# Transformer block with routed experts: GpSimd's side work in pieces of 512 columns, two rounds apart

## The edit

The joins of a chunk (`o1` and `o2`) are two steps instead of one, and outside the last head they stand two rounds apart, with the scale two rounds behind them. The five multiplications of the fold are five steps, two rounds apart, the one on the bias last. Each widening of 2048 columns becomes four of 512, in the stream two rounds apart, and VectorE's residual waits for the piece that it reads. In the last head the joins keep their rounds.

```diff
             if hh == H - 1 and j < NCH - 1:
-                closing[n + 2] += [("join", NG - 1, j), *(("inverse", NG - 1, j, i) for i in range(TPC))]
+                closing[n + 2] += [("join", NG - 1, j, 0), ("join", NG - 1, j, 1), *(("inverse", NG - 1, j, i) for i in range(TPC))]
                 closing[n + 3].append(("scale", NG - 1, j))
             elif hh % GH == GH - 1 and hh < H - 1:
-                closing[n + 3].append(("join", hh // GH, j))
+                closing[n + 3].append(("join", hh // GH, j, 0))
+                closing[n + 5].append(("join", hh // GH, j, 1))
                 for i in range(TPC):
                     closing[n + 3 + i // 2].append(("inverse", hh // GH, j, i))
-                closing[n + 5].append(("scale", hh // GH, j))
+                closing[n + 7].append(("scale", hh // GH, j))
...
-    closing[NR * (H - 3)].append(("fold",))
-    closing[last - 1].append(("widen", 0))
-    closing[last + 5].append(("widen", 1))
+    for k in range(KT + 1):
+        closing[NR * (H - 3) + 2 * k].append(("fold", k))
+    for t in range(TPC):
+        closing[last - 2 + 2 * t].append(("widen", 0, t))
+        closing[last + 6 + 2 * t].append(("widen", 1, t))
...
-                def widen(j):
+                def widen(j, t):
...
-                    nc.gpsimd.tensor_tensor(xc[:, j % 2], xc[:, j % 2], rows[:, 1:2].broadcast_to([P, TPC, C]), ALU.add).then_inc(xg_ready, 1)
+                    nc.gpsimd.tensor_tensor(xc[:, j % 2, t], xc[:, j % 2, t], rows[:, 1], ALU.add).then_inc(xg_ready, 1)
...
-                        pool.wait_ge(rows_in, ONE + 64 * (b + 1))
-                        nc.gpsimd.tensor_tensor(rows[:, 1], rows[:, 0], rows[:, 1], ALU.mult).then_inc(gabo, 1)
-                        for k in range(KT):
-                            nc.gpsimd.tensor_tensor(wot[:, k], wot[:, k], rows[:, 0], ALU.mult).then_inc(wo_gated, 1)
+                        k = step[1]
+                        if k == KT:
+                            nc.gpsimd.tensor_tensor(rows[:, 1], rows[:, 0], rows[:, 1], ALU.mult).then_inc(gabo, 1)
+                            continue
+                        if k == 0:
+                            pool.wait_ge(rows_in, ONE + 64 * (b + 1))
+                        nc.gpsimd.tensor_tensor(wot[:, k], wot[:, k], rows[:, 0], ALU.mult).then_inc(wo_gated, 1)
...
                     elif step[0] == "widen":
-                        widen(step[1])
+                        for t in range(TPC):
+                            widen(step[1], t)
...
+                    dve.wait_ge(xg_ready, ONE + TPC * ci + t + 1)
                     if t == 0:
-                        dve.wait_ge(xg_ready, ONE + ci + 1)
```

More of the change, by code:

```diff
@@ L239, in routing @@
 def routing():
-    out = [("join", NG - 1, NCH - 1)]
+    out = [("join", NG - 1, NCH - 1, 0), ("join", NG - 1, NCH - 1, 1)]
     for j in range(NCH):
@@ L920, in _ @@
                 nc.gpsimd.memset(part[:, :, :], -3e38).then_inc(ones_set, 1)
-                def widen(j):
-                    if j < 2:
+                def widen(j, t):
+                    if t:
+                        pass
+                    elif j < 2:
                         pool.wait_ge(gabo, ONE + b + 1)
@@ L928, in widen, with join @@
                         pool.wait_ge(c_in[j % 2], ONE + 32 * (b + 1))
-                    nc.gpsimd.tensor_tensor(xc[:, j % 2], xc[:, j % 2], rows[:, 1:2].broadcast_to([P, TPC, C]), ALU.add).then_inc(xg_ready, 1)
-                def join(g, j):
+                    nc.gpsimd.tensor_tensor(xc[:, j % 2, t], xc[:, j % 2, t], rows[:, 1], ALU.add).then_inc(xg_ready, 1)
+                def join(g, j, i):
                     nn = NCH * (GH * g + GH - 1) + j
                     cols = slice(j * CH, (j + 1) * CH)
-                    pool.wait_ge(o_moved[nn % 2], ONE + moved(NCH * H - 2 + nn % 2) * b + moved(nn))
-                    nc.gpsimd.tensor_tensor(ot[:, cols], ot[:, cols], o1[:, cols], ALU.add).then_inc(joined, 1)
-                    if j:
+                    if i == 0:
+                        pool.wait_ge(o_moved[nn % 2], ONE + moved(NCH * H - 2 + nn % 2) * b + moved(nn))
+                        nc.gpsimd.tensor_tensor(ot[:, cols], ot[:, cols], o1[:, cols], ALU.add).then_inc(joined, 1)
+                    elif j:
                         pool.wait_ge(joined, ONE + N_JOIN * (NG * b + g) + 2 * j)
@@ L984, in _ @@
                     elif kind == "fold":
-                        pool.wait_ge(rows_in, ONE + 64 * (b + 1))
-                        nc.gpsimd.tensor_tensor(rows[:, 1], rows[:, 0], rows[:, 1], ALU.mult).then_inc(gabo, 1)
-                        for k in range(KT):
-                            nc.gpsimd.tensor_tensor(wot[:, k], wot[:, k], rows[:, 0], ALU.mult).then_inc(wo_gated, 1)
+                        k = step[1]
[5 more added lines that the diff above has]
+                        nc.gpsimd.tensor_tensor(wot[:, k], wot[:, k], rows[:, 0], ALU.mult).then_inc(wo_gated, 1)
                     elif kind == "widen":
-                        widen(step[1])
+                        widen(*step[1:])
                     elif kind == "plus":
```

## What the kernel has to compute

```python
# x: (4, 2048, 512) f32, 16 heads of 32; mod from c, ga and gb with |.| >= 0.25
h = layernorm(x) * (1 + ca) + sa
q, k, v = split(h @ Wqkv.T + bqkv); q, k = rope(q), rope(k)
att = softmax(causal(q @ k.T / sqrt(32)))
x = x + ga * ((att @ v) @ Wo.T + bo)
h = layernorm(x) * (1 + cb) + sb
# 128 experts in the gate, 48 kept, top 8 of them, at most 192 tokens each
x = x + gb * experts(h)
```

## Baseline

| | |
|---|---|
| time, median of 3 | 4267.28 us (4266.71 to 4272.08) |
| span of the profiled execution | 4268.8 us |
| mean granted TensorE clock | 0.949 |
| TensorE matmul busy | 3857.2 us (90%) |
| VectorE busy | 2754.6 us (65%) |
| ScalarE busy | 1806.6 us (42%) |
| GpSimd busy | 2780.5 us (65%) |
| joins on GpSimd, 128x512 | 112 of 1.27 to 1.28 us |
| scales on GpSimd, 128x512 | 64 of 1.28 us |
| fold on GpSimd, 128x512 | 20 of 1.28 to 1.29 us |
| widenings on GpSimd, 128x2048 | 16 of 4.54 us |

### One profiled run, no edit

One profiled execution on the slowest core, in us unless ns is written; L12 is line 12 of the kernel. 1 busy time (PEld: TensorE's weight loads), 2 busy tenths in 40 slices (PEclk: granted clock), 3 DMA queues, 4 the chain that ended last, 5 costly groups with the idle time before them and its releaser, 6 DMA issues. The chain is left out here.

```text
span 4268.8 us, 81098 instructions
## 1 busy us (share of the span) xinstructions
PE 3857.2 (90%) x21344; PEld 2337.8 (55%) x21344; DVE 2754.6 (65%) x5889; ACT 1806.6 (42%) x3526; POOL 2780.5 (65%) x2251
## 2 busy tenths in 40 slices
PE   5989999987999999879899999879899999859998
PEld 2754544456744454457554544457545444547776
DVE  3767677466757767476667776567676774645655
ACT  1345555423355555332355555233455555211111
POOL 3768788824668878716678888427687888215554
PEclk8989999998999999989899999889899999979999
DMA  6543333242533333334433333425333332349997
GB/s 210 180 119 91 91 99 108 79 181 98 178 93 100 86 102 96 120 135 148 139 91 100 99 98 108 155 82 179 115 90 91 99 105 81 102 135 258 258 257 190
DMA packets 305135, 549.12 MB, mean 129 GB/s; under 512 B 59572, under 2 KB 99636, under 8 KB 301492
## 3 DMA queue, kind: packets, MB, share of 16 engines
q1 hardware_dynamic: 283192, 485.62, 37.8%
q0 software_dynamic: 21504, 58.40, 5.8%
HBM read 311.86 MB, written 174.85 MB: 114 GB/s over the span
## 5 line engine op out<-in xcount | busy, mean ns | idle before, releaser
L1141 ACT ACTIVATE Pt<-PS 128x512 f32<-128x512 f32 (+3 forms) x2560 | 1205.9, 542 | 1004.6 <-PE PS L1334 554.9
L1006 POOL TENSOR_TENSOR Sm<-Pt 128x512 f32<-128x512 f32 (+3 forms) x960 | 1029.5, 1078 | 389.6 <-ACT Pt L1141 383.6
L1653 DVE TENSOR_REDUCE part<-PS 128x1 f32<-128x512 f32 x1536 | 1003.5, 685 | 334.6 <-PE PS L1311 329.6
L1311 PE MATMUL PS<-QK 96*128 96x512 f32 (+3 forms) x2560 | 1026.8, 419 | 88.6 <-DVE mT L1668 24.4
L1334 PE MATMUL PS<-QK 97*128 97x512 f32 (+3 forms) x2560 | 991.8, 409 | 38.7 <-DMA QK<-mT 18.5
L1358 PE MATMUL PS<-Pt,V 128*32 128x512 f32 (+3 forms) x5120 | 870.0, 554 | 42.5 <-POOL Sm L1006 42.3
L1362 PE MATMUL PS<-Sm,onesv 128*32 128x512 f32 (+3 forms) x1920 | 818.8, 535 | 0.0
L1649 DVE CUSTOM_DVE_ANT_0 PS<-PS,consts 128x128 f32<-128x128 f32 (+3 forms) x1024 | 503.8, 495 | 415.8 <-PE PS L1311 408.5
L1334 PEld LDWEIGHTS PS<-QK 97*128 97x128 f32 x2560 | 488.0, 193 | 474.7 <-issue 345.7
L1006 POOL TENSOR_TENSOR Sm<-Sm,Pt 128x512 f32<-128x512 f32 (+1 forms) x640 | 713.2, 1114 | 50.2
L1311 PEld LDWEIGHTS PS<-QK 96*128 96x128 f32 x2560 | 496.0, 195 | 299.5 <-DVE part L1653 110.8
(11 more groups left out here) (169 smaller groups left out, 4962.6 us busy)
## 6 DMA issues: line engine op xcount, KB each, us to landing
QK<-qkd SPq DMA_DIRECT2D x720, 128.0 KB, 3.1
qkd<-st SPq DMA_DIRECT2D x64, 1024.0 KB, 4.5
Wg<-wgu SPq DMA_DIRECT2D x48, 768.0 KB
o<-od SPq DMA_DIRECT2D x448, 64.0 KB, 2.0
W<-wd SPq DMA_DIRECT2D x3, 6144.0 KB, 21.5
Wd<-wdn SPq DMA_DIRECT2D x48, 384.0 KB
xin<-x SPq DMA_DIRECT2D x16, 1024.0 KB, 7.9
vd<-vst SPq DMA_DIRECT2D x16, 1024.0 KB, 6.1
```

The costliest lines, as they stand in the source:

```text
L1006: nc.gpsimd.tensor_tensor(total, of[0][:, first:CH] if i == 1 else total, of[i][:, first:CH], ALU.add).then_inc(sum_done, 1)
L1141: nc.scalar.activation(Pt[:, t % NPT, first:CH], S2[t % NS2][:, first:CH], ACT.Exp, scale=SCALE).then_inc(exp_done, 1)
L1311: mm(s1[:, 0:w], QK[0:3 * HD, hh % 2, 0, qb * P:(qb + 1) * P], QK[0:3 * HD, hh % 2, 1, c * CH:c * CH + w], start=True, stop=True).then_inc ...
L1653: v.reduce_max(part[:, qb, cc:cc + 1], s1[:, 0:w], AX.X).then_inc(s1_dve, 1)
```

## Timing with the edit

The kernel needs nearly the same time, 0.29% less.

| | before | whole change |
|---|---|---|
| time, median | 4267.28 us | 4254.11 us (7 runs, 4246.27 to 4260.78) |
| ratio to before | 1 | 0.9971, 95% interval 0.9959 to 0.9982 |
| span of the profiled execution | 4268.8 us | 4244.5 us |
| mean granted TensorE clock | 0.949 | 0.952 |

The account below looks back on a forecast made before the run. The prediction took TensorE to set the pace in the scores stage, stopped by GpSimd's late sums. Waits of 42 us, less 6 left over and 7 given back, meant 29 us won: 4238 us, range 4223 to 4258.

Parts of the forecast that it names:

- TensorE waits for GpSimd's sums: Scores stage: TensorE sets the pace but stops where GpSimd's sums run late, 42.3 us in 26 waits.
- the only thing on the path to the end that the change touches: Scores stage: TensorE's waits for GpSimd's sums, 42.3 us, were claimed as the change's sole effect on the finish time.
- Three closings cost 1.28 us each: Head group closings: scale and both joins in a row, 3.86 us, stop TensorE 1.28 us; this excess should go.
- The remaining 16 us: Rest of the waits for sums, put down to the fold, first widening and a longer wait in the last batch.
- One operation of 1.28 us every second round: Fold and widenings in pieces: single GpSimd operations of about 1.28 us were claimed too short to stop TensorE.
- 1 to 2 us of wait a batch are left: Last heads: pieces of the second widening meet joins and scales, leaving this wait; 6 us in the sum.
- A widening in four pieces: GpSimd's widenings: 5.1 us in pieces for 4.55 whole; 16 of them add 9 us, half in the last heads.
- 7 us come back: Whole kernel: part of the gain returns as waits for ScalarE, the maxima or the granted clock, 7 us.
- 42 - 6 - 7 = 29: Whole kernel: 42 us of waits for sums, less 6 left over, less 7 given back, gives a 29 us gain.
- the one left over: Last heads: wait for sums that remains where widening pieces meet joins and scales, 6 us.
- the one given back: Whole kernel: gain lost again to waits for ScalarE, the maxima or the granted clock, 7 us.
- The other side, 4276 us,: Crowded last rounds: slower if 9 us of piece overhead landed whole on TensorE and old waits moved; slower chance 0.03.

## Review

### Why the prediction had the sign right and the size more than double

The change won about 12 us (ratio 0.9971, and 0.9975 in a second comparison), where 29 were forecast. The main cause that it did not win twice as much is a wait which it made. At the closing of a head group GpSimd adds the partial outputs (joins) and multiplies by 1/den (scale). The scale of chunk 0, put two rounds later though this chunk has no second join, held up SyncE's store of that chunk, and the twelve loads of the next head's queries and keys stood behind the store in the same queue. TensorE's waits for the tile of these loads rose from 32.6 to 45.6 us, and those right behind the twelve closings from nothing to 17.4. With that scale alone moved back the ratio was 0.9945 (0.9933 to 0.9958), 23 us; with the scale left late and the store put behind the loads it was 0.9945 too.

The prediction's steps in order:

- **"TensorE waits for GpSimd's sums, and this is what the change touches."** The first half held: the waits fell from 42.3 to 18.9 us. That it was *the only thing on the path to the end that the change touches* was the failed step. A GpSimd operation was looked at only as something that delays the next sum; nobody asked who waits for its own result. SyncE waited 14.0 us for scales before and 86.0 after; with the scale of chunk 0 alone moved back it still waited 60.9, and TensorE's waits for the loads at the closings were 0.8 us. So the harm sat in the 25 us of chunk 0, ahead of the loads. The Trainium skill, page "PSUM — Partial Sum Buffer", section "Engine vs sequencer instructions", calls the queues of ScalarE, VectorE and GpSimd strict FIFO; the trace here agrees for GpSimd, whose sums come behind its side work. It shows the same of SyncE's queue, where at the first closing the loads go out 6.3 us after the preceding move of a head's partial outputs instead of 3.9.
- **"Three closings cost 1.28 us each, so the excess should be gone."** The waits at the closings did go, but they were worth 9.5 us in the four batches, not 3 x 1.28 x 4 = 15.4: in the first two batches the third was 0.68 and 0.18 us, and others were missing or small. With only the joins apart the kernel was 12 us slower (ratio 1.0029); with the scale of chunk 0 early as well it was 10 us faster (0.9977). The mechanism was right, and its side effect outweighed it.
- **"The remaining 16 us are the fold, the first widening and a longer wait in the last batch."** (The fold multiplies the gate into the output weights and the bias, five operations; a widening adds the bias to the tokens of a chunk.) Read from both traces, the fold cost 5.6 us, the first widening 6.5, the second 14.2; 6.6 us are four waits of 1.3 to 1.8 us, one about 3.4 us into each stream of heads, where no side work stands, and they are there unchanged after. The prediction took the total without listing the 26 waits.
- **"One operation of 1.28 us every second round is too short to stop TensorE; 1 to 2 us of wait a batch are left, 6 us in all, where pieces meet joins and scales."** In the last heads and behind the fold 12.3 us are left. About 5.3 of them (1.31 to 1.40 us a batch) stand where a piece of the second widening and a join follow each other, as forecast. The rest is what the prediction put at nothing: 1.15 to 1.22 us a batch behind the single pieces of the first widening and 0.42 to 0.60 behind the last piece of the fold. GpSimd had no idle time there, as its sums follow each other without a break, and single operations of 1.28 us added up. With 6.6 us untouched that makes the 18.9. The fold and the widenings are all the same where the gain lies: alone in pieces they gave 21 us (ratio 0.9950).
- **"A widening in four pieces costs 5.1 us for 4.55, 9 us in all."** Measured 4 x 1.272 = 5.09 us for 4.54, and 80.3 us of GpSimd time for 72.6, so 7.7 us in all. The Trainium skill, page "GPSIMD Engine Reference", section "3.1 Elementwise — side-by-side cycle accounting", has 4497 ns for a two-input addition of 2048 fp32 elements; the trace has 4539. This extra did not reach TensorE in a way that a run shows.
- **"7 us come back through ScalarE, the maxima or the clock."** By these ways nothing came back that a run shows: waits for ScalarE's exponentials rose by 0.7 us, those for the maxima fell by about 2, and TensorE's matmuls in the streams of heads took 2325.5 and 2337.6 us in two profiles, not more than the 2341.4 of before. What came back, 13.0 us in one profile and 17.7 in the other, came through the loads, which had no term. The sum was 42 - 6 - 7 = 29; measured it is 42.3 - 6.6 - 12.3 - 13.0 = 10.4 us. So two terms were mis-sized, the one left over by 12.9 us and the one given back by 6.0. Of the two only the second has a test by time: freeing the loads won 11 us more. The clock was taken as 0.93 to 1.00; in the last head of the third batch it was 0.82 before the change.
- **The other side, 4276 us,** was to come from the overhead of the pieces. No such thing was seen; but a slowdown of that size was in the change, in its other half: 12 us with the joins apart and the scales late, and a gain of 10 once the scale of chunk 0 was early.

What stays open: with the joins alone apart, TensorE's waits for the sums and for the loads rose together by 2.9 us and the time by 12. In its profiled execution TensorE needed 2353.2 us for the matmuls of the four streams of heads, where it was 2341.4 before, at a granted clock of 0.96 to 0.97 in both. So part of the loss may be matmuls at the lower clock; but the same kernel with the early scale, 10 us faster than before, showed 2355.4 us in its one profile, which was the slowest of its eleven executions, so one execution can't settle it. Across all profiles a pattern shows: with the widenings and the fold whole the matmuls took 2341.4 to 2355.4 us (three profiles), with both in pieces 2325.5 to 2337.6 (five). Part of the gain of the pieces may thus be clock and not waits; two profiles of the same program differ by 12 us in this, so it is not shown.

### What to carry to other kernels

When a piece of work is moved later to break up a burst, list who waits for its result, the DMA issuing queue too, and what stands behind that wait: a store that nobody is in a hurry for can hold up a load that everybody needs. Delay only the pieces that have something to wait for, or put the loads ahead of the store. A total of waits in the profile mixes places, some of which the change does not touch; list them by place before writing all of it down as gain, and test the parts of a change one by one, since here one half gave 21 us and the other cost 12. The gains of parts need not add up either: with the loads free the two halves gave 21 and 10 us by themselves and 23 together.

### What the runs showed of the hardware

Two executions of one program differed by more than the change won, and most of it was the time of the same matmuls at another granted clock. The windows of the four streams of heads in the two profiled executions of the same changed kernel (columns: window, us, busy us and instructions of each engine, granted clock, DMA share, GB/s), first:

```profile
1167.45:1784.46 617.01, 583.90 (x3486) 299.42 (x3485) 406.99 (x979) 335.62 (x702) 500.44 (x456) 0.97 0.36 97
...
sum 2454.10, PE 2325.48 PEld 1194.00 DVE 1626.24 ACT 1344.73 POOL 2001.36; mean PE 581.37 PEld 298.50 DVE 406.56 ACT 336.18 POOL 500.34
```

and again:

```profile
1168.26:1792.88 624.62, 589.97 (x3486) 301.48 (x3485) 406.93 (x979) 335.98 (x702) 500.19 (x456) 0.96 0.35 96
...
sum 2468.82, PE 2337.62 PEld 1197.79 DVE 1626.73 ACT 1344.75 POOL 2000.15; mean PE 584.41 PEld 299.45 DVE 406.68 ACT 336.19 POOL 500.04
```

One program, the same matmuls, 14.7 us apart, of which TensorE's busy time is 12.1; the busy times of VectorE, ScalarE and GpSimd agree within 1.3 us. The second batch alone took 617.0 us at 0.97 and 624.6 at 0.96.

In the last head of a batch, where the long waits of before stood, the clock itself was better after the change: over a stretch of 47 us near the end of each of the four streams it was 0.89, 0.93, 0.82 and 0.93 before, and 0.96 in all four after. In the two other kernels with the widenings whole it was 0.82 to 0.93, in the four other profiles with pieces 0.93 to 1.00. The stretch of the third batch before:

```profile
2663.93:2710.93 47.00, 42.08 (x170) 17.12 (x170) 12.99 (x22) 15.52 (x35) 35.46 (x29) 0.82 0.14 40
```

and after:

```profile
2657.35:2704.35 47.00, 43.07 (x177) 17.39 (x172) 18.62 (x28) 17.24 (x35) 40.20 (x36) 0.96 0.27 75
```

A granted clock of 0.82 is a mean of 2.4 GHz and 1.2 GHz. In this stretch it was at the lower level (0.50) twice, from 2668 to 2673 us and from 2683 to 2688:

```profile
2668.00:2673.00 5.00, 5.00 (x18) 2.10 (x17) 3.39 (x4) 3.13 (x6) 2.65 (x4) 0.50 0.21 69
2683.00:2688.00 5.00, 3.30 (x19) 1.06 (x19) 3.02 (x4) 0.20 (x1) 4.84 (x6) 0.50 0.00 0
```

The two widenings had stopped TensorE for waits of 1.64 us (ending at 2667) and 2.41 us (ending at 2685). The Trainium skill, page "TensorE: Matmul & The Clock Gate", section "What's actually happening", has the clock fall to half where TensorE has been idle; that the stretches without the long waits were granted more agrees with it, in all four batches. The length of the wait alone does not settle it: in the second batch a wait of 1.63 us was followed by 5 us at 1.00, and one of 4.52 us by 5 us at 0.50.
